# Cross-attention with image tokens: row loads three tiles ahead, part splits at other places of the slots, and side products ahead of the main product

**Profile.** One profiled execution on the slowest core, in us unless ns is written; L12 is line 12 of the kernel. 1 busy time (PEld: TensorE's weight loads), 2 busy tenths in 40 slices (PEclk: granted clock), 3 DMA queues, 4 the chain that ended last, 5 costly groups with the idle time before them and its releaser, 6 DMA issues.

```text
span 788.4 us, 24513 instructions
## 1 busy us (share of the span) xinstructions
PE 702.5 (89%) x7773; PEld 593.3 (75%) x7773; DVE 652.7 (83%) x2524; ACT 585.9 (74%) x1657; POOL 447.3 (57%) x504
## 2 busy tenths in 40 slices
PE   5999757898999999999999999999999999999775
PEld 3667557787888888787788888878888888888663
DVE  4578966988889888888888988888888889888874
ACT  2136388887888888888888888888888888888761
POOL 3210023665666676766666666666666666676544
PEclk9999969999999999999999999999999999999999
DMA  8676334556666556656566676666556666565522
GB/s 319 232 195 185 69 96 116 135 140 136 150 150 152 136 140 150 144 142 140 142 145 153 153 150 146 154 151 150 140 140 145 150 150 152 133 143 135 121 63 80
DMA packets 187938, 114.78 MB, mean 146 GB/s; under 512 B 149016, under 2 KB 165416, under 8 KB 187888
## 3 DMA queue, kind: packets, MB, share of 16 engines
q1 hardware_dynamic: 187888, 114.15, 58.7%
HBM read 57.38 MB, written 20.97 MB: 99 GB/s over the span
## 4 chain that ended last, share of the span: by engine, by line
PE 44%; DVE 22%; ACT 12%; issue 10%; DMA 6%; SPq 3%; POOL 2%; DVEq 1%; ACTq 0%; POOLq 0%
PE ps L1321 13%; PE ps L1348 11%; DVE area L1063 6%; ACT area L699 5%; ACT area L810 5%; PE ps L1366 5%; PE ps L1309 4%; DMA area<-area 3%; PE ps L1274 3%; DVE area L1043 3%; PE ps L1297 2%; PE ps L1333 2%; PE ps L1357 2%; DVE area L876 2%; DMA xT<-x_hl 2%
## 5 line engine op out<-in xcount | busy, mean ns | idle before, releaser
L810 ACT ACTIVATE area<-ps,area,row_c 128x150 f32<-128x150 f32 x640 | 256.1, 486 | 1.3
L699 ACT ACTIVATE area<-ps 128x512 f16<-128x512 f32 (+4 forms) x400 | 172.3, 431 | 91.9 <-PE ps L1297 34.3
L1348 PE MATMUL ps<-t_main,area 128*128 128x187 f16 x1920 | 187.2, 247 | 12.9 <-ACT area L699 11.6
L596 POOL TENSOR_TENSOR area<-area 128x128 f16<-128x128 f32 x160 | 67.8, 424 | 203.4 <-ACT area L699 195.6
L1348 PEld LDWEIGHTS ps<-t_main,area 128*128 128x128 f16 x1920 | 160.4, 98 | 29.5 <-issue 24.3
L1063 DVE CUSTOM_DVE_ANT_0 area<-ps,area 128x150 f32<-128x150 f32 x640 | 161.1, 307 | 12.4 <-PE ps L1357 12.3
L1321 PE MATMUL ps<-wo_hl,area 128*128 128x320 f16 x960 | 152.5, 302 | 12.2 <-DMA area<-area 11.0
L1043 DVE TENSOR_REDUCE area<-ps 128x4 f32<-128x600 f32 x160 | 124.6, 779 | 32.1 <-PE ps L1309 26.5
L1297 PE MATMUL ps<-xT,wq_hl 128*128 128x128 f16 x2400 | 146.7, 221 | 4.6 <-DMA xT<-x_hl 4.6
L1297 PEld LDWEIGHTS ps<-xT,wq_hl 128*128 128x128 f16 x2400 | 140.2, 99 | 6.0 <-issue 3.0
L1054 DVE TENSOR_TENSOR area<-ps,area 128x512 f16<-128x512 f32 x160 | 110.0, 687 | 35.7 <-ACT area L699 34.5
(11 more groups left out here) (111 smaller groups left out, 818.4 us busy)
## 6 DMA issues: line engine op xcount, KB each, us to landing
area<-q_back SPq DMA_DIRECT2D x128, 160.0 KB, 3.3
x_in<-in_x SPq DMA_DIRECT2D x32, 320.0 KB, 3.2
q_back<-area SPq DMA_DIRECT2D x32, 320.0 KB, 2.2
area<-in_x SPq DMA_DIRECT2D x32, 320.0 KB, 3.1
out<-area SPq DMA_DIRECT2D x32, 320.0 KB, 2.3
area<-area SPq DMA_TRANSPOSE x224, 2.3
area<-in_L_xattn_W_k SPq DMA_DIRECT2D x2, 1280.0 KB, 11.1
area<-in_L_xattn_W_v SPq DMA_DIRECT2D x1, 2560.0 KB, 18.0
```

The costliest lines, as they stand in the source:

```text
L699: return nc.scalar.activation(o, i, ACT.Copy, scale=scale)
L810: last = nc.scalar.activation(e[:, g, j, :], src, ACT.Exp, bias=s_bias[:, par, j // 2, j % 2:j % 2 + 1], scale=row_c[:, u:u + 1])
L1348: nc.tensor.matmul(ps[:, BANK_N + pr, hh * W:(hh + 1) * W], eT[:, par, e_part, j * P:(j + 1) * P], t_main[:, t_part, b, g * HG + j, :], st ...
```

**Starting point.**

| what | before |
|---|---|
| median of three runs | 790.81 us |
| profiled execution: its time, its span | 790.2 us, 788.4 us |
| busy share of the span: TensorE matmul, VectorE, ScalarE, GpSimd | 89%, 83%, 74%, 57% |
| mean granted TensorE clock | 0.983 of full speed |
| chain that ended last, by engine | TensorE 44%, VectorE 22%, ScalarE 12%, issue 10%, DMA 6% |
| passes of the text's output product (L1321), 960 matmuls | 152.5 us busy, five matmuls a pass, so 0.79 us a pass |
| busy in the 41 us from 380 us on (two tiles): TensorE, VectorE, ScalarE, GpSimd | 38.41, 35.87, 34.48, 27.53 us |

**Computes.**

```python
q = heads(x @ W_q)
k_t, v_t = heads(text @ W_k), heads(text @ W_v)
probs_t = softmax(einsum('bhsd,bhtd->bhst', q, k_t) * scale)
text_out = einsum('bhst,bhtd->bhsd', probs_t, v_t)
k_ip, v_ip = heads(ip @ W_k_ip), heads(ip @ W_v_ip)
attn_scores = einsum('bhsd,bhnd->bhsn', q, k_ip) * scale
qsem = l2norm(einsum('bhst,bte->bhse', probs_t, text))
sem = einsum('bhse,bne->bhsn', qsem, l2norm(ip))
probs_ip = softmax(attn_scores + 0.5 * sem) * mask[None, None, :, None]
ip_out = einsum('bhsn,bhnd->bhsd', probs_ip, v_ip)
out = (merge(text_out) + merge(ip_out)) @ W_out + b_out + x
```

**Patch.** Every operation stays; its place or its order changes.

- Input rows of tile n+3 (before: n+2) are loaded in slot 3 of tile n; their squares are summed by ScalarE in slot 4 (before: slot 0 of the next tile), ahead of the small exponential. GpSimd scales the rows in slot 0 (before: 1) and makes their low part in slot 1 (before: 2); ScalarE makes the high part at the head of slot 1. The transposing DMA goes in slot 2 (before: 3).
- The text's high part is made at the head of slot 3 (before: behind the statistics' copy), the low part in slot 3 (before: 4), ahead of the norm's power; the transposing DMA goes in slot 4 (before: slot 0 of the next tile).
- The residual's bias is added in slot 2 of the next tile, without the wait for the image's maximum.
- TensorE: the second pass of the text's output product stands ahead of the main product in slot 1, and the first of four chunks of the queries' product ahead of it in slot 4.
- The last pair but one is unrolled as well.

```diff
             lo, hi = b * PPB, (b + 1) * PPB
-            SEGMENTS += [(lo, lo + 1, b), (lo + 1, hi - 1, b), (hi - 1, hi, b)]
+            tail = 2 if b == B - 1 else 1
+            SEGMENTS += [(lo, lo + 1, b), (lo + 1, hi - tail, b)]
+            SEGMENTS += [(p, p + 1, b) for p in range(hi - tail, hi)]
...
+        def rows_ahead(n):
+            return not known(n) or n + 3 < NT
...
             transpose_x(0)
+            sp.wait_ge(xhat_ready, 1)
+            load_x(2, 0)
...
             for n, u, _b, _f in tiles(sp):
-                if loads_ahead(n):
-                    sp.wait_ge(xhat_ready, n + 1)
-                    load_x(n + 2, u)
                 for g in range(NG):
-                    if g == 0 and not before(n, 2):
-                        transpose_text(n - 2)
                     transpose_rest(n * NG + g, (u * NG + g) % 2)
...
-                    if g == 3 and loads_ahead(n):
+                    if g == 2 and loads_ahead(n):
                         transpose_x(n + 2)
+                    if g == 3 and rows_ahead(n):
+                        sp.wait_ge(xhat_ready, n + 2)
+                        load_x(n + 3, 1 - u)
+                    if g == 4 and not before(n, 1):
+                        transpose_text(n - 1)
...
             def residual(n, u):
                 pool.wait_ge(ld_res[u], (n - u + 2) * 8)
-                pool.wait_ge(diff_ready, n + 1)
...
                     rest_low(n * NG + g, (u * NG + g) % 2, g)
-                    if g == 0 and not before(n, 2):
-                        residual(n - 2, u)
+                    if g == 0 and loads_ahead(n):
+                        unit_rows(n + 2, u)
                     if g == 1 and not before(n, 2):
                         pip_low(n - 2)
                     if g == 1 and loads_ahead(n):
-                        unit_rows(n + 2, u)
+                        x_low(n + 2)
                     if g == 2 and not before(n, 1):
                         text_part(n - 1, 1 - u)
-                    if g == 2 and loads_ahead(n):
-                        x_low(n + 2)
+                        residual(n - 1, 1 - u)
+                    if g == 3 and not before(n, 1):
+                        text_low(n - 1)
...
-                    if g == 4 and not before(n, 1):
-                        text_low(n - 1)
...
+            row_squares(2, 0)
             exps(0, 0, 0, 0)
...
+                    if g == 1 and loads_ahead(n):
+                        x_high(n + 2)
+                    if g == 3 and not before(n, 1):
+                        text_high(n - 1)
                     e_high(i, par)
...
                         copy_stats(i - 1, (g - 1) % NG, u if g >= 1 else 1 - u)
-                    if g == 3 and not before(n, 1):
-                        text_high(n - 1)
...
-                    if g == 0 and loads_ahead(n):
-                        row_squares(n + 2, u)
-                    if g == 1 and loads_ahead(n):
-                        x_high(n + 2)
+                    if g == 4 and rows_ahead(n):
+                        row_squares(n + 3, 1 - u)
                     if g == 4 and not before(n, 1):
                         exp_ip(n - 1)
...
+                    if g == 1 and not before(n, 2):
+                        text_product(n - 2, 0, PASSES[1:2])
+                    if g == 4 and loads_ahead(n):
+                        if before(n, 2):
+                            pe.wait_ge(q_lo[0], n + 2)
+                            pe.wait_ge(q_lo[1], n + 2)
+                        else:
+                            residual_added(pe, n - 1)
+                        queries(n + 2, (0,))
...
                         main_product(i - 1, 1 - par, (g - 1) % NG, pb)
...
                     if g == 1 and not before(n, 2):
-                        text_product(n - 2, 0, PASSES[1:])
+                        text_product(n - 2, 0, PASSES[2:])
...
                     if g == 4 and loads_ahead(n):
-                        if not before(n, 2):
-                            residual_added(pe, n - 1)
-                        else:
-                            pe.wait_ge(q_lo[0], n + 2)
-                            pe.wait_ge(q_lo[1], n + 2)
-                        queries(n + 2, range(4))
+                        queries(n + 2, range(1, 4))
```

More of the change, by code:

```diff
@@ L478, in _ @@
                         sp.dma_start(out_t[n - 2], y[:, u, :]).then_inc(st_y[u], 16)
-            transpose_text(NT - 2)
             transpose_pip(NT - 2)
@@ L617, in _ @@
                         norm_inverse(n - 1, g - 3)
-                    if g == 4 and not before(n, 1):
-                        text_low(n - 1)
             pip_low(NT - 2)
-            residual(NT - 2, 0)
             norm_inverse(NT - 1, 0)
@@ L1288, in queries @@
             def queries(n, chunks):
-                if 0 in chunks:
-                    pe.wait_ge(ld_xT, 16 * (n + 1))
+                pe.wait_ge(ld_xT, 16 * (n + 1))
                 for k in chunks:
```

**After the run.** Run time went up by 3.4%.

The changed kernel takes 818.05 us (median of 6 runs, 816.71 to 819.48) beside 790.14 us before (six runs as well); the ratio is 1.034 (95% interval 1.0319 to 1.0361). It is slower by 28 us. The prediction was 786.5 us, between 774 and 798.

A forecast was written before the change was run, and what follows sets the result against it. TensorE was taken to bound the repeated tiles, with a second chain through VectorE and ScalarE setting the pace at the seam. Recovered waits of 12.5 us less 8.5 us given back, about 4 us net, gave 786.5 us, between 774 and 798.

The forecast's parts named there:

- VectorE's chain sets the pace at the seam: Between tiles: VectorE finishes the previous tile's tail, then takes the next group's maxima; exponentials follow, and TensorE waits for those.
- two TensorE waits, 8.5 and 4.0 us: Waits before the fifth slot's main product and for the transposed text, recovered by the moves: 12.5 us at best.
- the first chunk of the queries' product fills a free gap: In front of the fifth slot's main product on TensorE: the chunk fills 8.5 us of waiting in 27 gaps.
- the row squares would push the small exponential back by 0.3 us in each tile: ScalarE, after the statistics' copy: 0.72 us of squares delay the exponential, sum and maxima, 8 to 9 us in thirty tiles.
- slack takes most of the text's pass in the second slot: Five text matmuls ahead of the main product (about 0.8 us) delay the dots by less, mostly taken by slack.
- the second chain: At the seam: VectorE's two tail steps with ScalarE's small exponential between, then maxima and exponentials; about 0.3 us later per tile.
- strongest way to the other side: VectorE's chain alone sets the seam: filled gaps return as exponential waits, 0.3 us and a similar second-slot delay paid, about 799 us.

**Why the prediction was wrong.**

The 28 us come from two delays, one behind the other on VectorE's chain at the seam of two tiles. The first is a chunk of the queries' product, which the change put ahead of the main product in the last slot of a tile: with this chunk alone put back behind the main product the kernel took 803.1 us, so 15.0 us came back. The second is a hold of VectorE by GpSimd. The change moved GpSimd's scaling of the next rows (1.25 us) to the stretch in which VectorE finishes the image softmax. VectorE's image weights, 20 columns, last in most tiles until GpSimd's operation ends: 1.02 us on average, 0.61 before (there beside GpSimd's bias sum), and 0.24 when no such operation is beside them. With one wait on GpSimd that starts the scaling after VectorE's tail, and nothing else of the change altered, the kernel took 789.3 us, so 28.8 us came back.

Those 28.8 us are more than the hold that the change added, for the wait also ends the hold of before. The image weights' own saving, 0.78 us in 32 tiles, is 25 us, of which 0.41 us a tile, 13 us, are new with the change; the product right behind them falls from 308 to 242 ns, its length before, which is 2 us more. So an estimated 15 us of the loss are the longer hold, worked out from these averages. The chunk's 15.0 us contain some 2.5 us of it, as the image weights took 943 ns with the chunk behind; what is left of the chunk, 12.5 us, and the 15 us of the hold make up the 28 us. With both undone the kernel took 780.3 us.

Beside this, the Trainium skill, "SBUF — State Buffer", section "SBUF: two separate sides", says that VectorE and GpSimd share one pair of ports under an exclusive lock for a whole instruction, that VectorE needs it for its two-port modes or, against a GpSimd operation that reads SBUF, for two inputs in SBUF, and that whoever starts second is blocked entirely. The traces agree: at a seam of either kernel the image weights start behind GpSimd's operation (by 0.06 us after the change, 0.94 before) and end within 0.03 us of its end, and written with two inputs in SBUF the operation was held alike (949 ns on average). The runs show the hold itself; that the ports are its means is the page's account. A reduction and a reciprocal on VectorE, 0.23 and 0.28 us, ran at their usual length in the kernel before while GpSimd's bias sum was under way; they were not held.

Point by point:

- That VectorE's chain sets the pace at the seam was right. It is by this chain that the time was lost, and it explains why a longer VectorE operation of 20 columns costs as much time as it does.
- That two TensorE waits, 8.5 and 4.0 us, would be recovered was right for the waits and wrong for the sum. They vanished from the trace, and 33.0 us of waiting for VectorE's low part of the queries took their place. A filled gap shortened nothing here, as the chain that ended later ran through another engine.
- That the first chunk of the queries' product fills a free gap was wrong. The chunk takes 0.84 us (from 388.60 to the main product's start at 389.44 in the kernel with the scaling held back) and the gap was 0.31 us on average (8.5 us in 27 gaps), so the main product and VectorE's dots behind it start later. With the scaling held back, the dots of that slot start 2.95 us after its scores with the chunk ahead (idle 0.70 us before) and 2.53 us with it behind (idle 0.30 us). Putting the chunk alone back took the kernel from 818.1 to 803.1 us, and with the scaling held back from 789.3 to 780.3 us. The next lines have the scores (L1316), the chunk (L1304), the main product (L1355) and the dots (L1071), with the chunk ahead and then behind:

```profile
387.89 0.44 PE L1316 MATMUL ps<-k_tab,area 128*128 128x154 f16 x4 [0.36 <-ACT area L817]
...
388.60 1.00 PE L1304 MATMUL ps<-xT,wq_hl 128*128 128x128 f16 x15
...
389.44 1.15 PE L1355 MATMUL ps<-t_main,area 128*128 128x187 f16 x12
...
390.84 0.32 DVE L1071 CUSTOM_DVE_ANT_0 area<-ps,area 128x150 f32<-128x150 f32 x1 [0.70 <-PE ps L1364]
```

```profile
383.36 0.44 PE L1316 MATMUL ps<-k_tab,area 128*128 128x154 f16 x4 [0.40 <-ACT area L817]
...
384.49 1.15 PE L1355 MATMUL ps<-t_main,area 128*128 128x187 f16 x12 [0.25 <-ACT area L706]
...
385.89 0.32 DVE L1071 CUSTOM_DVE_ANT_0 area<-ps,area 128x150 f32<-128x150 f32 x1 [0.30 <-PE ps L1364]
```

- That the row squares would push the small exponential back by 0.3 us in each tile, 8 to 9 us in all, did not happen. In every tile the exponential starts 0.03 us after the end of the difference that it needs. At one seam after the change the copy of the statistics ends 0.68 us ahead of that difference (384.80 and 385.48), where at one before it was 0.42 us (395.00 and 395.42), and the squares (0.73 us from 384.70) took up that stretch. The term came to nothing.
- That slack takes most of the text's pass in the second slot was right: with that pass alone left ahead the time was 803.1 us, with both side products behind 802.3 us.
- The steps that failed are two terms of the sum. The chunk stood in it as a gain, a gap filled at no price, and it cost 15.0 us. GpSimd's scaling at the seam did not stand in it at all, and made the hold of VectorE longer by an estimated 15 us. The list of what is given back on the second chain held ScalarE's squares and the text's pass alone; GpSimd was not looked at, though the timeline before showed an operation of 20 columns at 0.65 us that ended with GpSimd's. The prediction's strongest way to the other side, about 799 us, had the right path, with the filled gaps coming back as waits, but priced the squares and the text's pass in place of these two, and so fell short of 818 us.

With the chunk behind and the scaling held back the kernel took 780.3 us, 1.6% under the kernel before (interval 1.2 to 2.0%), and 11.3 us less than that kernel's median beside it (791.6 us). The old hold behind the bias sum, 0.61 to 0.24 us in each of 32 tiles, is an estimated 11.8 us, as much as all of that. So no run shows that the other moves of the change are worth anything; the kernel before with this hold alone ended was not run.

**What to carry to other kernels.**

Before an operation moves on GpSimd, look at which VectorE operations run in that stretch, and whether one of them there is longer than its shape elsewhere: a held operation shows as busy, not as waiting, and gives itself away by ending with GpSimd's. Where VectorE is on the chain and GpSimd is not, let GpSimd wait. And a side product fits ahead of the main one only if it is no longer than the gap, and only if its input is there by then.

**What the runs showed of the hardware.**

- A tensor_scalar and a tensor_tensor of 128x20 fp32 values, 0.24 and 0.18 us where nothing held them, lasted up to 1.28 and 1.26 us beside a GpSimd tensor_tensor of 128x640; rewriting the one as the other changed the average from 1020 to 949 ns and gained 2 us of 818, no more than the runs scatter.
- Holding GpSimd's scaling back, which left GpSimd idle ahead of it for 22.7 and 26.0 us in 30 tiles, made the kernel 29 and 23 us faster (with the chunk ahead and behind).
